# One load queue in order of use, a later second half of the maxima, and a score ring of two in a perceiver block

## The diff under test

All input loads are issued by SP, in the order x, first constants, context 0, Wk, Wq, context 1, Wv and so on; before, ACT issued x, the first constants and Wk beside SP's list. The two middle `V`/`M` placements shift, ACT splits context chunks 2 and 3 together after `K(1, 1)` and rounds Wv before `K(0, 1)`, and DVE makes Wv's low part one item earlier. The maxima of chunks 2 and 3 for the second half (`MH`) leave the projection stage and stand one half-group at a time behind steps 0 to 3, in banks 6 and 7; `MB(1)` follows step 4. The score ring has two places. The row sums of the output weights on ACT move: those of `wo_pad` beside the later values, those of `wo_lat` to steps 0 to 3. The warm-up spin has 13 matmuls, 11 before.

```diff
@@ project_order
-    order = [("X",), ("K", 0, 0), ("QP",), ("K", 1, 0)] + K(1) + V(0, 1) + M(0, 0) + V(2, 3) + M(1, 0) + V(4)
-    order += M(0, 1) + K(2) + M(1, 1) + V(5, 6, 7) + M(0, 2) + K(3) + M(1, 2) + V(8, 9, 10) + M(0, 3)
-    order += V(11, 12) + M(1, 3) + [("UP",), ("MB", 0), ("MB", 1)]
-    return order + [("S", s) for s in range(len(STEPS))]
+    order = [("X",), ("K", 0, 0), ("QP",), ("K", 1, 0)] + K(1) + M(0, 0) + V(0, 1) + M(1, 0) + V(2)
+    order += M(0, 1) + V(3, 4) + K(2) + M(1, 1) + V(5, 6, 7, 8) + M(0, 2) + K(3) + V(9, 10) + M(0, 3)
+    order += V(11, 12) + [("UP",), ("MB", 0)]
+    late = [[("MH", n, f)] for n in (2, 3) for f in range(2)] + [[("MB", 1)]]
+    for s in range(len(STEPS)):
+        order += [("S", s)] + (late[s] if s < len(late) else [])
+    return order
...
-SC = 3
+M_HALVES = [(c, n, f) for _, c, n in M_GROUPS for f in range(2)] + [(1,) + i[1:] for i in ORDER if i[0] == "MH"]
+SC = 2
...
+        def max_banks(c, n, f):
+            at = 4 + 2 * (f if ("M", c, n) in M_GROUPS else 1)
+            return banks[:, at:at + 2]
@@ SP
+            sp.dma_start(x_in[0:NQ, :], io["x"]).then_inc(x_loaded, 16)
+            sp.dma_start(const[:, 0:C_FIRST], io["table"][:, 0:C_FIRST]).then_inc(first_loaded, 16)
             load_context(0)
+            sp.dma_start(wkv[:, :, 0:D], io["wk"].rearrange(by_rows, p=P)).then_inc(wk_loaded, 16)
             sp.dma_start(wq[:], io["wq"].rearrange(by_rows, p=P)).then_inc(wq_loaded, 16)
             load_context(1)
@@ PE
-            keep_clock(11, what=warm)
+            keep_clock(13, what=warm)
...
-            def max_scores(c, n):
+            def max_scores(c, n, f, before):
                 pe.wait_ge(qbd_ready, c + 1)
                 pe.wait_ge(khi_ready, DC * n + c + 1)
-                for g in range(PAIRS):
-                    if g % 2 == 0:
-                        m_free(M_GROUPS.index(("M", c, n)), g // 2)
+                i = M_HALVES.index((c, n, f))
+                if i >= before:
+                    pe.wait_ge(m_taken, i - before + 1)
+                for g in (2 * f, 2 * f + 1):
                     at = slice(g * PAIR, (g + 1) * PAIR)
-                    ins = pe.matmul(m_bank[g][:, 0:width(n)],
+                    ins = pe.matmul(max_banks(c, n, f)[:, g % 2, 0:width(n)],
...
 def project_bias():
                 pe.wait_ge(bias_ready, 1)
+                pe.wait_ge(m_taken, len(M_HALVES))
@@ ACT
-            act.dma_start(x_in[0:NQ, :], io["x"]).then_inc(x_loaded, 16)
-            act.dma_start(const[:, 0:C_FIRST], io["table"][:, 0:C_FIRST]).then_inc(first_loaded, 16)
-            act.dma_start(wkv[:, :, 0:D], io["wk"].rearrange("(c p) n -> p c n", p=P)).then_inc(wk_loaded, 16)
...
                     if item == ("K", 1, 0):
                         split_hi(1)
-                    elif item == ("K", 0, 1):
                         act.wait_ge(wv_loaded, 16)
                         act.activation(w_hi[:, :, D:2 * D], wkv[:, :, D:2 * D], ACT.Copy).then_inc(vhi_ready, 1)
-                    elif item[1] == 1 and item[2] + 1 < NCH:
-                        split_hi(item[2] + 1)
+                    elif item == ("K", 1, 1):
+                        split_hi(2)
+                        split_hi(3)
...
-                elif item[0] == "MB":
-                    keep_max(item[1])
+                elif item == ("MB", 0):
+                    keep_max(0)
...
+                    elif s == 5:
+                        keep_max(1)
@@ DVE
-                    elif item == ("K", 1, 1):
+                    elif item == ("K", 0, 1):
                         dve.wait_ge(vhi_ready, 1)
                         dve.tensor_tensor(w_lo[:, :, D:2 * D], wkv[:, :, D:2 * D], w_hi[:, :, D:2 * D].bitcast(F32),
                                           ALU.subtract).then_inc(vlo_ready, 1)
```

More of the change, by code:

```diff
@@ L449, in project_v @@
                     ins.then_inc(v_full, 1)
-            def m_free(i, half):
-                if i:
-                    pe.wait_ge(m_taken, 2 * (i - 1) + half + 1)
-            def max_scores(c, n):
+            def max_scores(c, n, f, before):
                 pe.wait_ge(qbd_ready, c + 1)
                 pe.wait_ge(khi_ready, DC * n + c + 1)
-                for g in range(PAIRS):
-                    if g % 2 == 0:
-                        m_free(M_GROUPS.index(("M", c, n)), g // 2)
+                i = M_HALVES.index((c, n, f))
+                if i >= before:
+                    pe.wait_ge(m_taken, i - before + 1)
+                for g in (2 * f, 2 * f + 1):
                     at = slice(g * PAIR, (g + 1) * PAIR)
-                    ins = pe.matmul(m_bank[g][:, 0:width(n)],
+                    ins = pe.matmul(max_banks(c, n, f)[:, g % 2, 0:width(n)],
                                     qbd_hi[at, c, 2 * g:2 * g + 2, :].rearrange("p h q -> p (h q)"),
                                     k_hi[at, c, cols(n)], start=True, stop=True)
-                    if g % 2:
-                        ins.then_inc(m_full, 1)
+                ins.then_inc(m_full, 1)
             def spread_max(c):
@@ L489, in score @@
                     pe.wait_ge(m_taken, 2 * len(M_GROUPS) - 1)
-                elif s == 2:
-                    pe.wait_ge(m_taken, 2 * len(M_GROUPS))
                 if s >= SC:
@@ L566, in _ @@
                 elif item[0] == "M":
-                    max_scores(*item[1:])
+                    for f in range(2):
+                        max_scores(*item[1:], f, 2)
+                elif item[0] == "MH":
+                    max_scores(1, *item[1:], 1)
                 elif item[0] == "MB":
@@ L580, in _ @@
                     if s == len(STEPS) - 3:
-                        pe.wait_ge(p_ready, len(STEPS) - 2)
                         project_bias()
@@ L756, in _ @@
                     keep_v(item[1] // 2)
-                elif item[0] == "MB":
-                    keep_max(item[1])
+                    j = item[1] // 2 - 3
+                    if j >= 0:
+                        if j == 0:
+                            act.wait_ge(wo_loaded, 16)
+                        else:
+                            act.wait_ge(wo_summed, j)
+                        sum_rows(wo_pad, j, wo_mean[:, j:j + 1], wo_summed)
+                elif item == ("MB", 0):
+                    keep_max(0)
                 elif item[0] == "S":
@@ L767, in _ @@
                                    s_bank[0:r, s % SC * 2:s % SC * 2 + 2, 0:n * HALF * NQ].rearrange("p h (t i) -> p h t i", t=n), ACT.Exp, scale=DH ** -0.5).then_inc(p_ready, 1)
[L768 to L775, removed]
+                    if s < 4:
+                        if s == 0:
                             act.wait_ge(wol_loaded, 16 * 2)
@@ L778, in _ @@
                         else:
-                            act.wait_ge(wol_summed, s - 7)
-                        i = s - 7
-                        sum_rows(wo_lat[i // 2], i % 2, wo_mean[:, 4 + i:5 + i], wol_summed)
+                            act.wait_ge(wol_summed, s)
+                        sum_rows(wo_lat[s // 2], s % 2, wo_mean[:, 4 + s:5 + s], wol_summed)
+                    elif s == 5:
+                        keep_max(1)
             def token_scale(L, src, factor, eps):
@@ L885, in split_q, with keep_max @@
                 dve.tensor_tensor(q_lo[:], q_f[:], q_hi[:].bitcast(F32), ALU.subtract).then_inc(q_split, 1)
[L887 to L894, removed]
+            def keep_max(c, n, f):
+                i = M_HALVES.index((c, n, f))
+                dve.wait_ge(m_full, i + 1)
+                dve.tensor_reduce(maxima[:, c, 2 * f:2 * f + 2, n], max_banks(c, n, f)[:, :, 0:width(n, real=True)],
+                                  AX.X, ALU.max).then_inc(m_taken, 1)
+                if n == NCH - 1 and f == 1:
+                    dve.wait_ge(m_taken, i + 1)
                     dve.tensor_reduce(row_max[:, c], maxima[:, c], AX.X, ALU.max).then_inc(row_max_ready, 1)
@@ L917, in _ @@
                 elif item[0] == "M":
-                    keep_max(*item[1:])
+                    for f in range(2):
+                        keep_max(*item[1:], f)
+                elif item[0] == "MH":
+                    keep_max(1, *item[1:])
                 elif item[0] == "S":
                     s = item[1]
-                    if s < DC:
-                        dve.wait_ge(mb_ready, s + 1)
-                        dve.memset(o_ps[s], 0.0).then_inc(o_cleared, 1)
+                    if s in (0, NP - 1):
+                        c = int(s > 0)
+                        dve.wait_ge(mb_ready, c + 1)
+                        dve.memset(o_ps[c], 0.0).then_inc(o_cleared, 1)
                     if s == NP:
@@ L929, in _ @@
                         divide(0, 1)
-                    elif s == 3:
+                    elif s == 4:
                         dve.wait_ge(xbo_ready, 1)
                         layer_stats(x_bo[:], 1, P)
-                    elif s == 4:
+                    elif s == 5:
                         dve.wait_ge(mv_ready, 2)
```

## The program it belongs to

```python
def xattn(q, k, v):                      # q: layernorm(x) (64 x 256), k = v = ctx (1601 x 256)
    qh = split_heads(q @ Wq + bq)
    kh = split_heads(k @ Wk + bk)
    vh = split_heads(v @ Wv + bv)
    scores = einsum('bhsd,bhtd->bhst', qh, kh) / sqrt(16)
    attn = softmax(scores, axis=-1)
    return merge(einsum('bhst,bhtd->bhsd', attn, vh)) @ Wo + bo
x = x + xattn(layernorm(x), ctx, ctx)
x = x + attn(layernorm(x))               # causal global, then windowed grouped-query attention
x = x + ffn(layernorm(x))                # 8 experts, top 1
```

## Baseline

| | |
|---|---|
| time, median of 3 (range) | 110.9 us (110.51 to 111.1) |
| profiled execution | 110.78 us; span of its slowest core 109.0 us, of the others 106.7 to 109.0 us |
| PE, DVE, ACT, POOL busy | 92.2, 41.5, 41.6, 36.8 us |
| mean granted PE clock, slowest core | 0.905 |
| first key projection starts | 11.13 us |
| PE busy in 11 to 17.4 us, in 17.4 to 24.6 us | 4.92 us, 5.01 us |
| `UP` starts | 47.97 us |
| first weigh starts | 55.64 us |
| maxima (L891), 16 reductions | 14.9 us |
| Exp (L766), 14 | 13.3 us |

### Its profile

One profiled execution on the slowest core, in us unless ns is written; L12 is line 12 of the kernel. 1 busy time (PEld: TensorE's weight loads), 2 busy tenths in 40 slices (PEclk: granted clock), 3 DMA queues, 4 the chain that ended last, 5 costly groups with the idle time before them and its releaser, 6 DMA issues.

```text
span 109.0 us, 2474 instructions; the slowest of 8 cores (106.7 to 109.0 us)
## 1 busy us (share of the span) xinstructions
PE 92.2 (85%) x1049; PEld 64.0 (59%) x1049; DVE 41.5 (38%) x100; ACT 41.6 (38%) x93; POOL 36.8 (34%) x56
## 2 busy tenths in 40 slices
PE   6920985929999989899759999997998999899990
PEld 2300874809868867689658888884453536354530
DVE  0211434240468795988040006000637124313831
ACT  1330123450222724232199859761065217313120
POOL 3002005716000399000000099989997006003000
PEclk9997555555599999999999999999999999999999
DMA  2999977999200000000000000000000000000001
GB/s 20 216 229 297 276 118 233 342 341 318 102 3 6 0 0 0 0 0 6 3 0 6 0 6 3 6 6 0 0 6 0 0 0 3 0 6 0 0 0 24
DMA packets 4651, 7.02 MB, mean 64 GB/s; under 512 B 344, under 2 KB 4384, under 8 KB 4384
## 3 DMA queue, kind: packets, MB, share of 16 engines
q1 hardware_dynamic: 4144, 6.46, 20.8%
q10 hardware_dynamic: 496, 0.40, 1.5%
HBM read 6.80 MB, written 0.07 MB: 63 GB/s over the span
## 4 chain that ended last, share of the span: by engine, by line
PE 57%; DVE 11%; POOL 10%; DMA 8%; ACT 7%; issue 3%; ACTq 1%; DVEq 0%; POOLq 0%
PE banks L432 13%; DMA wkv<-wk_dram 8%; PE banks L446 7%; PE banks L394 5%; PE banks L503 5%; DVE maxima L891 4%; PE banks L674 3%; POOL wo_pad L352 3%; PE banks L464 3%; POOL bv_part L360 3%; PE banks L528 2%; ACT k_hi L726 2%; PE banks L543 2%; POOL bv_wo L361 2%; PE banks L657 2%
## 5 line engine op out<-in xcount | busy, mean ns | idle before, releaser
L891 DVE TENSOR_REDUCE maxima<-banks 128x2 f32<-128x896 f32 (+2 forms) x16 | 14.9, 986 | 5.7 <-PE banks L464 5.6
L301 POOL TENSOR_TENSOR ctx_lo<-raw,ctx_hi 128x448 fp32r<-128x448 f32 (+2 forms) x6 | 6.7, 1133 | 29.1 <-ACT ctx_hi L711 29.1
L766 ACT ACTIVATE probs<-banks 128x1024 f32<-128x1024 f32 (+1 forms) x14 | 13.3, 966 | 3.2 <-PE banks L513 3.0
L394 PE MATMUL banks<-ident_b 128*128 128x512 bf16 x43 | 12.2, 381 | 0.0
L726 ACT ACTIVATE k_hi<-banks,const 128x448 fp32r<-128x448 f32 (+2 forms) x8 | 4.8, 596 | 16.1 <-PE banks L432 16.1
L446 PE MATMUL banks<-w_hi,ctx_hi 128*128 128x256 f32 (+1 forms) x26 | 9.0, 348 | 2.1 <-DVE w_lo L913 2.1
L528 PE MATMUL banks<-probs,v 128*17 128x64 f32 (+1 forms) x416 | 8.3, 220 | 1.7 <-ACT probs L766 1.7
L432 PE MATMUL banks<-ctx_hi,w_hi 128*128 128x448 f32 (+2 forms) x16 | 6.1, 473 | 4.2 <-DVE w_hi L859 2.8
L877 DVE SCALAR_TENSOR_TENSOR k_lo<-banks,const,k_hi 128x448 fp32r<-128x448 f32 (+2 forms) x8 | 5.1, 635 | 9.0 <-ACT k_hi L726 9.0
L528 PEld LDWEIGHTS banks<-probs,v 128*17 128x17 f32 (+1 forms) x416 | 6.1, 97 | 3.8 <-DVE banks L923 1.9
L446 PE MATMUL banks<-w_lo,ctx_hi 128*128 128x256 f32 (+1 forms) x26 | 8.3, 319 | 0.0
(11 more groups left out here) (173 smaller groups left out, 179.0 us busy)
## 6 DMA issues: line engine op xcount, KB each, us to landing
ew<-expert_w_dram SPq DMA_DIRECT2D x1, 2048.0 KB, 14.5
raw<-ctx_t_dram SPq DMA_DIRECT2D x2, 448.0 KB, 9.6
wo_pad<-wo_dram SPq DMA_DIRECT2D x1, 512.0 KB, 12.4
raw<-ctx_t_dram SPq DMA_DIRECT2D x1, 449.0 KB, 11.6
lqkv<-l_wqkv_dram SPq DMA_DIRECT2D x1, 384.0 KB, 13.5
raw<-ctx_t_dram SPq DMA_DIRECT2D x1, 256.0 KB, 3.8
wq<-wq_dram SPq DMA_DIRECT2D x1, 256.0 KB, 5.5
wkv<-wk_dram ACTq DMA_DIRECT2D x1, 256.0 KB, 8.6
```

The lines of the kernel that those rows point to most:

```text
L301: pool.tensor_tensor(ctx_lo[:, e, c], raw[:, e, c], ctx_hi[:, e, c].bitcast(F32), ALU.subtract).then_inc((lo0_ready, lo1_ready)[e], 1)
L394: pe.matmul(idle, what[:], what[:].unsqueeze(1).to_broadcast([P, 4, P]), start=True, stop=True)
L766: act.activation(probs[s % PR][0:r, :, 0:n].rearrange("p h t i q -> p h t (i q)"), s_bank[0:r, s % SC * 2:s % SC * 2 + 2, 0:n * HALF * NQ] ...
L891: dve.tensor_reduce(maxima[:, c, 2 * f:2 * f + 2, n], banks[:, 4 + 2 * f:6 + 2 * f, 0:width(n, real=True)], AX.X, ALU.max).then_inc(m_take ...
```

## Measured

The edit saved 8.3% of the run time.

The changed kernel takes 101.77 us, median of four runs (101.51 to 102.14), beside 111.0 us (110.51 to 111.62) for the kernel before: a ratio of 0.9168, 95% interval 0.9113 to 0.9223, or 9.2 us less. The profiled execution took 102.14 us; the span of its slowest core is 100.4 us, of the others 98.0 to 100.2 us.

What follows compares the result with a forecast made beforehand. TensorE's work and the loads before it were taken to bound the kernel up to 48 us, DVE's maxima close behind. Terms of -3.8, -7.5, -2.1, -1.7 and -0.6 sum to -15.7 us: 95.5 us predicted, range 92 to 100.

Steps and rivals of the forecast that it cites:

- Wk lands near 6 us, the projections start near 7.3 us, 3.8 us earlier: Kernel start: with 648 KB up to and with Wk, projections start near 7.3 instead of 11.1 us, -3.8 us.
- The clock stays at full, 7.5 us: Between 11 and 30 us: PE busy until the projections keeps clock 1.0, so some 15 us of half-clock matmul halves, -7.5 us.
- the forecast's condition that a short gap is safe: Before the projections: warm multiplies reach about 6.8 us, projections start near 7.3 us, and the clock stays at 1.0.
- The wait for Wv's low part goes, 2.1 us: TensorE's wait for the low part of Wv, 2.1 us, disappears.
- The 1.7 us wait before the first weighing and the bias's 0.6 us go: First weighing no longer stands behind the second half's spread maxima: its 1.7 us wait and the bias's 0.6 us go.
- The ring of two (two places for scores, where there were three) costs nearly nothing: Score steps: nearly nothing given back; Exp about 1.0 us plus row sum about 0.6 us stay just under PE's 1.7 us.
- the way to a slower kernel that the forecast named: Clock still falls and every step waits for ScalarE's Exp and row sum: about 113 us; chance of slower 0.02.

## Afterwards

### Why the direction was right and the size was not

The main cause of the measured 9.2 us is that TensorE loses less time ahead of the last weighing, to waits and to the half clock behind them, and no single edit holds it. The span of the slowest core fell by 8.6 us, from 109.0 to 100.4 us. The first projection starts 2.1 us sooner. Behind it the waits are 4.5 us shorter: 2.1 us for the low part of Wv (the value projection's weights), 1.4 us ahead of the first weighing (the weighted sum of the values), 0.6 us for the bias, and 0.4 us for the maxima (0.6 us, now 0.2). About 2 us is matmul work that no longer runs at half clock (15.3 us of it before, 11.2 us after). That makes 8.6 us.

Putting back one part at a time, the rest of the change in place, gave: Wv rounded late, with the earlier order of splits, values and maxima, 106.67 us (4.9 us over the changed kernel's 101.77); the second half's maxima and spread ahead of the score steps, 105.27 us (+3.5); the first small loads and Wk (the key projection's weights) issued by a second engine, 104.91 us (+3.1). By their ratios to the kernel before, taken on their own chip (0.9574, 0.9446, 0.943 against 0.9168), they are worth 4.1, 2.8 and 2.6 per cent, 9.5 together where the whole change gave 8.3, so they overlap a little. The largest is the first.

The prediction was 95.5 us, in a range of 92 to 100; the kernel took 101.77 us. The points in turn:

- **Wk lands near 6 us, the projections start near 7.3 us, 3.8 us earlier: too large.** Wk landed at 8.38 us on the slowest core and the first projection moved from 11.13 to 8.99 us, 2.1 us. I had divided the 648 KB up to Wk by the rate at which two issuing engines fill the DMA engines, and taken one queue to serve its loads strictly one after another. Both readings failed. Up to 5 us the kernel before moved 115 to 147 GB/s over its eight cores, and the changed kernel with its first loads back on a second engine 104 to 153; the changed kernel itself moved 51 to 81, with its large loads issued later (the first chunk at 1.94 us and Wk at 2.41 us, 0.72 and 1.93 us before). Whether the count of queues or the later issue makes the slow start was not taken apart. And with the loads behind Wk held back until it had landed, Wk's rounding began at 6.64 to 7.40 us instead of 7.70 to 8.43 us: what stands behind it in the queue shares the DMA engines, and costs about 1.1 us. Even then only 118, 78 and 99 KB moved in the microseconds from 2 to 5 us, and 263 KB in the next. Holding the rest back gained nothing in all, 102.22 us, because Wq then came late. The Trainium skill, "DMA: Bandwidth & Descriptors", section "Two DMAs through the same engine are not ordered", says that descriptors of one queue start in order but are pipelined, and that nothing orders transfers across the 16 engines; the earlier landing with an empty queue behind Wk agrees.

- **The clock stays at full, 7.5 us: this is the step that failed most.** I had expected TensorE to be busy up to about 6.8 us, the projections to follow near 7.3 us, and the clock to hold over that gap. The warm matmuls did not last as long: 13 of them at 0.43 us would have reached 6.8 us, but the last ones came every 0.22 us and they ended at 5.8 us on the slowest core. With the transposes of x behind them PE was busy until 6.0 us and then idled for 3.0 us, 1.8 to 3.0 us over the eight cores. The granted clock of the slowest core, 1.00 until 8 us, stood at 0.50 from 9 to 21.6 us. The half-clock matmul work fell only from 15.3 to 11.2 us, so the clock gave back about 2 us ((15.3 - 11.2) / 2), 5.5 us less than forecast.

  Wk's late landing is only part of it. In the kernel with Wv rounded late, one core had Wk early and idled for 0.5 us before the first projection, as forecast, and 0.6 us behind its first two matmuls; its granted clock still fell, to 0.53 over the stretch from 10 to 13 us. In the run with the loads behind Wk held back, a core that idled for 0.5, 0.2 and 0.7 us fell to 0.51 in the same stretch. With 14 more warm matmuls, so that PE went from one to the other without a pause, the clock held at 1.00 from 9.2 to 13.6 us on the slowest core and the kernel took 99.92 us. Even there it fell a little later on five cores of eight, behind a 1.4 us wait for the second chunk. So the idea that an idle TensorE brings the clock down is borne out, but not the forecast's condition that a short gap is safe.

  The size was wrong too. A core of that run whose clock stayed at full in all these stretches spanned 97.3 us, against 100.4 us for the slowest core of the changed kernel: 3.1 us, not 5.5. A faster PE then waited 1.4 us for the second chunk's rounding, 0.6 us for its low part on POOL and 0.6 us for Wv's low part, the last two new. The Trainium skill, "TensorE: Matmul & The Clock Gate", section "What's actually happening", says that "the default state is throttled, and activity releases the throttle"; the trace agrees, at 0.50 after 3.0 us of idling and at 1.00 again after PE had worked almost without a gap from 15.3 to 21.6 us.

- **The wait for Wv's low part goes, 2.1 us: right, and worth more.** With Wv rounded late again, and the earlier order of splits, values and maxima, the wait was 2.1 us and the kernel 4.9 us slower. Filling that wait with five matmuls that compute nothing brought it from 106.67 to 104.29 us (2.0 us by the ratios), though Wv came no sooner. So 2.0 to 2.4 us of the 4.9, about half, is the clock, which the forecast had put on the start alone. The order was not put back without the late rounding, so what it costs by itself is open.

- **The 1.7 us wait before the first weighing and the bias's 0.6 us go: right.** They measured 0.3 us and nothing. With maxima and spread put back the 1.7 us returned. PE's wait was not all of it: the bias came 3.3 us later than in the changed kernel, on a core that had run alike up to 20.4 us, and 1.5 us of that is half clock behind the 1.7 us wait (weighing and scores 0.99, 1.58, 0.42 and 0.84 us where they take 0.64, 0.91, 0.23 and 0.57). In the kernel before, a 1.7 us wait had not lowered the clock on the core I read, and I took it for safe; behind the same wait two cores of eight lost it with the maxima put back.

- **The ring of two (two places for scores, where there were three) costs nearly nothing: agrees with the trace.** The weighings wait 0.3 us for Exp in all after the change. It was not tried against a ring of three. So of the way to a slower kernel that the forecast named, the clock falling and every step waiting for ScalarE, the first half came and the second did not.

The forecast summed to -15.7 us. Start and clock came out at -2.1 and about -2 us instead of -3.8 and -7.5, which is 7.2 us of shortfall; the wait ahead of the first weighing kept 0.3 us. Against that, the waits for maxima fell by 0.4 us, which the sum had left out. With the second half's maxima put back ahead of the score steps those waits were 1.1 us, so the relief of VectorE is what shortened them. The rest of the difference, about 0.6 us, is that the time of the kernel fell by 9.2 us and the span of its slowest core by 8.6 us.

### What to carry to other kernels

An idle stretch of TensorE costs its length and often, for some microseconds behind it, half the matmul rate; price both, do not take a short gap for safe because one core kept its clock behind it, and fill the stretch with matmuls that compute nothing only up to when the operands really land, read from the trace after the change. When several loads are put on one queue, take neither the rate of a busy stretch for its first microseconds nor the bytes ahead alone as what a load waits for. Before a doubled clock is booked as half the time, look at which rounding or split each faster product will wait for.

### What the hardware showed that was not expected

- The granted clock in the profile can be wrong. In the kernel before, core 7 shows 1.00 in this stretch:

```profile
11.00:17.40 6.40, 5.00 (x21) 4.53 (x21) 2.54 (x7) 2.31 (x5) 0.62 (x1) 1.00 0.96 237
```

  but its pairs of 256-column projections take what they take on core 6, which shows 0.50. Core 7, then core 6:

```profile
14.30 0.63 PE L432 MATMUL banks<-ctx_hi,w_lo 128*128 128x256 f32 x2
```

```profile
14.99 0.63 PE L432 MATMUL banks<-ctx_hi,w_lo 128*128 128x256 f32 x2
```

  With 14 warm matmuls in front the same pair takes 0.40 us. So the durations decide. The start of every core is another such place: the changed kernel's slowest core shows 1.00 from the first slice, yet its warm matmuls start 0.43 us apart up to 4.43 us and 0.22 us apart behind that. The Trainium skill, "TensorE: Matmul & The Clock Gate", section "Seeing it yourself", calls the clock's trace events unreliable on this chip; this row agrees.

- Five matmuls that compute nothing, in a wait of 2.1 us, made a kernel 2.0 us (by the ratios to the kernel before) to 2.4 us faster (106.67 to 104.29 us).

- The clock can fall behind very short gaps: on one core two gaps of 0.5 and 0.6 us between 7.0 and 8.6 us were followed by a mean granted clock of 0.53 from 10 to 13 us.

- The same wait of 1.7 us lowers the clock on some cores and not on others: in one execution of the kernel with the maxima put back ahead of the steps, two of eight cores lost it behind that wait and took 0.99 us for a weighing that takes 0.64 us at full clock.
